# Maxima and reciprocals in PSUM, routing moved, and values by head in the first layer of a two-layer transformer

### What does this kernel compute?

```python
xn = _layernorm(x, axis=-1)
q = einsum('bse,edh->bsdh', xn, Wq) + bq          # E=512, D=16, H=32
k, v = ...                                         # D=16, 8 heads, each repeated 4 times
scores = einsum('bsdh,bseh->bsde', q, k) / sqrt(D) # 16 x 16 per token
attn = softmax(scores)
s = einsum('bsde,bseh->bsdh', attn, v)

# feed-forward of layer 0: the two best of three experts, chosen per batch by its first token
text = mean(abs(xn[:, 307:, :])); vision = mean(abs(xn[:, :307, :]))   # per batch
gate_logits = concat([xn, text / (vision + 1e-8)]) @ gate_w + gate_b
gate_scores = softmax(gate_logits)
top_val, top_idx = top_k(gate_scores, 2)
top_val = top_val / (sum(top_val) + 1e-8)
for i in range(2):
    j = top_idx[:, 0, i]                           # token 0 of the batch decides
    moe = moe + top_val[..., i:i+1] * (act_j(xn @ w1[j] + b1[j]) @ w2[j] + b2[j])
x = x + s * silu(moe)                              # act: tanh, gelu, silu
# layer 1: causal attention with rotary embedding, and a 4-bit quantized feed-forward
```

### What was edited?

The row maxima and the reciprocals of the attention's sums move from SBUF to bank 1 of PSUM. The transposes and projections of a chunk spread over banks 0, 2 and 3 in place of 0 and 1, and the four gatings of a chunk share bank 0. The first batch is weighed and routed ahead of its projections; the second is weighed and routed by VectorE at steps 4 and 6 of the first chunk, with its statistics and magnitudes moved there as well, and TensorE waits for that routing before it transposes the second chunk. The columns of the weights for v (and their bias) are permuted, so that v lies head by head and GpSimd reads it with stride one. Smaller moves: the pieces of x are held elsewhere, some small transfers are issued by another queue, and the second biases are staged in an existing buffer.

```diff
...
         moe = sb("moe", [P, TPC, E])
         pa, pb = sb("pa", [P, D, D, HKV]), sb("pb", [P, D, HKV, D])
         sc, at = sb("sc", [P, D, D]), sb("at", [P, D, D])
-        smax, rsum = sb("smax", [P, D]), sb("rsum", [P, 2, D])
...
         coef, coef2 = sb("coef", [P, TPC, SL]), sb("coef2", [P, TPC, SL])
         bank = ctx.enter_context(nc.psum_tensor("bank", [P, 8, 512], F32))
 
+        smax = bank[:, 1, 0:D]
+        rsum = bank[:, 1, D:3 * D].rearrange("p (u d) -> p u d", u=2)
+        b2f = t0[0:BR, 0]
         qst, w3f = wst[:, WB - 1], flat(wst[:, 1])[:, 0:KT * QKV].rearrange("p (k q) -> p k q", k=KT)
         pa_row = pa[:, :, :, :].rearrange("p a b c -> p (a b c)")
         gwr, junk = pa_row[0:1, 0:E * EXPERTS], pa_row[0:1, E * EXPERTS:(E + 1) * EXPERTS + E - EXPERTS]
-        x3 = pb[:, :, :, :].rearrange("p a b c -> p (a b c)").rearrange("p (t e) -> p t e", t=TPC)
+        magnitude = pb[:, :, :, :].rearrange("p a b c -> p (a b c)").rearrange("p (t e) -> p t e", t=TPC)
         qkv_row = flat(qkv[:, :, :])
         brow, bqr = qkv_row[0:1, 0:QB], qkv_row[0:1, QB:QB + E]
+        v_turned = w3f[:, :, 2 * NB:QB].rearrange("p k (d h) -> p k h d", h=HKV)
...
         def piece(c):
 
-            return (xb[:, 0], xb[:, 1], moe[:, :, :], x3)[c]
+            return (xb[:, 0], xb[:, 1], xb[:, 2], moe[:, :, :])[c]
 
         def piece_in(c):
-            return (xin[0], xin[1], xs_in[0], xs_in[1])[c]
+            return (xin[0], xin[1], xin[2], x3_in)[c]
+
+        def turn_bank(t):
+            return bank[:, (0, 2, 0, 3)[t]]
+
+        def project_bank(t):
+            return bank[:, (0, 2, 3, 0)[t]]
+
+        def router_bank(b):
+            return bank[:, (5, 0)[b]]
 
         block = ctx.enter_context(nc.Block())
...
                 if i > 0:
                     pool.wait_ge(redB, i)
                 a = at[:, :, :].rearrange("p d (o e) -> p d o e", o=1).broadcast_to([P, D, HKV, D])
-                v = qkv[:, t, 2 * NB:3 * NB].rearrange("p (o e h) -> p o h e", o=1, h=HKV).broadcast_to([P, D, HKV, D])
+                v = qkv[:, t, 2 * NB:3 * NB].rearrange("p (o h e) -> p o h e", o=1, h=HKV).broadcast_to([P, D, HKV, D])
                 pool.tensor_tensor(pb[:, :, :, :], a, v, ALU.mult).then_inc(p2_done, 1)
 
             scales(0)
             scales(1)
             pool.wait_ge(w3_hi, 1)
-            pool.tensor_tensor(w3l[:, :, :], w3f, w3h[:, :, :].bitcast(F32), ALU.subtract).then_inc(w3_lo, 1)
+            pool.tensor_tensor(w3l[:, :, 0:2 * NB], w3f[:, :, 0:2 * NB], w3h[:, :, 0:2 * NB].bitcast(F32), ALU.subtract)
+            pool.tensor_tensor(w3l[:, :, 2 * NB:QB].rearrange("p k (h d) -> p k h d", h=HKV), v_turned,
+                               w3h[:, :, 2 * NB:QB].bitcast(F32).rearrange("p k (h d) -> p k h d", h=HKV), ALU.subtract)
+            pool.tensor_tensor(w3l[:, :, QB:], w3f[:, :, QB:], w3h[:, :, QB:].bitcast(F32), ALU.subtract)
+            pool.drain().then_inc(w3_lo, 1)
             scales(2)
-            scales(3)
             pool.wait_ge(lrow_ready, B)
+            pool.wait_ge(w1_ready, 1)
             scores(0, 0)
             low_part_w2(1)
+            scales(3)
+            pool.wait_ge(abs_done, 3 * TPC)
             for c in range(CHUNKS):
                 if c > 0:
                     scores(c, 0)
...
+            act.dma_start(strength[:, :, :], strength_d).then_inc(strength_in, 16)
+            act.wait_ge(consts, 1)
+            act.activation(weighed[:, 0, 0:1], neg_half[:, 0:1], ACT.Abs)
 
             def magnitudes(c):
                 act.wait_ge(piece_in(c), 16)
                 act.wait_ge(mean_done, c + 1)
-                act.drain()
                 for t in range(TPC):
                     k = c * TPC + t
-                    act.activation(bank[:, (2, 3, 6, 7)[t]], piece(c)[:, t], ACT.Abs, bias=nmean[:, k:k + 1],
+                    if c < 2 and t % 2 == 0:
+                        act.drain()
+                    to = (bank[:, 6 + t % 2], bank[:, 6 + t % 2], magnitude[:, t], moe[:, t])[c]
+                    act.activation(to, piece(c)[:, t], ACT.Abs, bias=nmean[:, k:k + 1],
                                    accum_out=abs_sum[:, k:k + 1]).then_inc(abs_done, 1)
...
                 act.wait_ge(moe_ready, c * TPC + t + 1)
                 if c + 1 < CHUNKS:
-                    act.wait_ge(qkv_ready, (c + 1) * TPC + t % 2 + 3)
-                if t >= 2:
-                    act.wait_ge(x1_ready, c * TPC + t - 1)
-                act.activation(bank[:, t % 2], moe[:, t], ACT.Silu).then_inc(gate_ready, 1)
+                    act.wait_ge(qkv_ready, (c + 2) * TPC)
+                if t >= 1:
+                    act.wait_ge(x1_ready, c * TPC + t)
+                act.activation(bank[:, 0], moe[:, t], ACT.Silu).then_inc(gate_ready, 1)
 
             def exponentials(c, t):
...
             magnitudes(0)
             first_token(0)
+            magnitudes(1)
             normalize(0, 0)
             normalize(0, 1)
-            magnitudes(1)
+            high_part_x(0, 0)
             act.wait_ge(q_summed, 1)
-            act.activation(w3h[:, :, :], w3f, ACT.Copy).then_inc(w3_hi, 1)
-            high_part_x(0, 0)
+            act.activation(w3h[:, :, 0:2 * NB], w3f[:, :, 0:2 * NB], ACT.Copy)
+            act.activation(w3h[:, :, 2 * NB:QB].rearrange("p k (h d) -> p k h d", h=HKV), v_turned, ACT.Copy)
+            act.activation(w3h[:, :, QB:], w3f[:, :, QB:], ACT.Copy)
+            act.drain().then_inc(w3_hi, 1)
             normalize(0, 2)
             high_part_x(0, 1)
             normalize(0, 3)
             high_part_x(0, 2)
             high_part_x(0, 3)
-            magnitudes(2)
             first_token(1)
-            magnitudes(3)
             high_part_w(0)
             high_part_w(1)
+            magnitudes(2)
 
             for c in range(CHUNKS):
                 for m in range(NF):
...
                         first_slot(c)
                     if c == 0 and m in (0, 1):
                         high_part_w(2 + m)
+                    if c == 0 and m == 2:
+                        magnitudes(3)
                     if c == 1 and m in (4, 6):
                         high_part_w(4 + (m - 4) // 2)
                     if c == 2 and m in (0, 1):
...
                     dve.drain()
                 dve.drain().then_inc(lrow_ready, 1)
 
-            def route(b):
-
+            def weigh(b):
                 tiles = slice(b * BT, b * BT + BT)
                 dve.wait_ge(abs_done, (b + 1) * BT)
                 dve.wait_ge(rstd_done, 2 * b + 2)
...
                 for k in range(2):
                     dve.tensor_tensor(weighed[:, k, tiles], strength[:, k, tiles], abs_sum[:, tiles], ALU.mult)
                 dve.drain().then_inc(weighed_done, 1)
+
+            def route(b):
+
+                at_bank = router_bank(b)
                 dve.wait_ge(lrow_ps, b + 1)
...
-                dve.tensor_copy(logits0[:, :], bank[:, 5, 2 * BT:2 * BT + EXPERTS])
-                dve.tensor_copy(ge[:, :], bank[:, 5, 2 * BT + 2 * EXPERTS:2 * BT + 3 * EXPERTS])
-                dve.tensor_reduce(means[:, :], bank[:, 5, 0:2 * BT].rearrange("p (k t) -> p k t", k=2), AX.X, ALU.add)
+                dve.tensor_copy(logits0[:, :], at_bank[:, 2 * BT:2 * BT + EXPERTS])
+                dve.tensor_copy(ge[:, :], at_bank[:, 2 * BT + 2 * EXPERTS:2 * BT + 3 * EXPERTS])
+                dve.tensor_reduce(means[:, :], at_bank[:, 0:2 * BT].rearrange("p (k t) -> p k t", k=2), AX.X, ALU.add)
...
             def projected(c, t):
                 i = c * TPC + t
                 dve.wait_ge(qkv_ps, i + 1)
-                dve.tensor_tensor(qkv[:, t], bank[:, t % 2, 0:QKV], bias_row[:, c // 2], ALU.add).then_inc(qkv_ready, 1)
+                dve.tensor_tensor(qkv[:, t], project_bank(t)[:, 0:QKV], bias_row[:, c // 2], ALU.add).then_inc(qkv_ready, 1)
 
             def scores(c, t):
                 dve.wait_ge(p1_done, c * TPC + t + 1)
                 dve.tensor_reduce(sc[:, :, :], pa[:, :, :, :], AX.X, ALU.add).then_inc(redA, 1)
                 dve.drain()
-                dve.tensor_reduce(smax[:, :], sc[:, :, :], AX.X, ALU.max)
-                dve.drain()
-                dve.tensor_tensor(sc[:, :, :], sc[:, :, :], smax[:, :].rearrange("p (d o) -> p d o", o=1).broadcast_to([P, D, D]),
+                dve.tensor_reduce(smax, sc[:, :, :], AX.X, ALU.max)
+                dve.drain()
+                dve.tensor_tensor(sc[:, :, :], sc[:, :, :], smax.rearrange("p (d o) -> p d o", o=1).broadcast_to([P, D, D]),
                                   ALU.subtract).then_inc(sc_ready, 1)
 
             def sums(c, t):
...
 
             def finish(c, t):
                 dve.wait_ge(gate_ready, c * TPC + t + 1)
-                m4 = bank[:, t % 2].rearrange("p (a g) -> p a g", g=G)
+                m4 = bank[:, 0].rearrange("p (a g) -> p a g", g=G)
                 s4 = s_sb[:, t].rearrange("p d (h o) -> p (d h) o", o=1).broadcast_to([P, NB, G])
```

(111 more changed lines are left out.)

### What does the profiler show before the change?

How to read it: one execution, slowest core, us unless ns; L and a number is a source line. 1 busy time by engine, 2 the same in 40 slices (tenths; PEclk the granted TensorE clock), 3 DMA queues, 4 the chain that set the end, 5 groups by cost and what they waited for, 6 DMA issues and landing times. The chain is left out here.

```text
span 1634.0 us, 21148 instructions
## 1 busy us (share of the span) xinstructions
PE 1382.8 (85%) x6642; PEld 947.6 (58%) x6642; DVE 1126.6 (69%) x2489; ACT 617.1 (38%) x856; POOL 357.1 (22%) x385
## 2 busy tenths in 40 slices
PE   3468886974688459999999995999999999999968
PEld 2347574753556347777777763555555555555447
DVE  6898979895554455555545443888888888888337
ACT  3544644352333101111111110166666666666732
POOL 1565546453222100000000000022122122212211
PEclk9789888987698769999999997599999999999979
DMA  6210100002343310001000003111211121120042
GB/s 202 97 52 1 52 26 26 1 26 70 131 162 134 117 40 19 21 19 34 20 20 17 10 0 65 31 30 30 56 35 30 31 59 30 31 48 13 2 150 83
DMA packets 47632, 82.53 MB, mean 51 GB/s; under 512 B 8692, under 2 KB 16196, under 8 KB 47540
## 3 DMA queue, kind: packets, MB, share of 16 engines
q1 hardware_dynamic: 43986, 79.70, 16.8%
q10 hardware_dynamic: 3554, 1.70, 0.4%
HBM read 56.85 MB, written 24.26 MB: 50 GB/s over the span
## 5 line engine op out<-in xcount | busy, mean ns | idle before, releaser
L1608 ACT ACTIVATE f_prob<-f_bank 128x1024 f32<-128x1024 f32 (+3 forms) x384 | 302.1, 811 | 187.1 <-PE f_bank L1705 183.3
L1628 DVE CUSTOM_DVE_ANT_0 f_bank<-f_bank,f_mask 128x128 f32<-128x128 f32 (+3 forms) x512 | 247.5, 504 | 67.4 <-PE f_bank L1687 55.0
L1687 PE MATMUL f_bank<-f_kst,f_qst 96*128 96x512 f32 (+3 forms) x768 | 271.2, 398 | 14.9 <-DMA f_qst<-q_scr 12.8
L1687 PEld LDWEIGHTS f_bank<-f_kst,f_qst 96*128 96x128 f32 x768 | 148.2, 197 | 162.1 <-DVE f_mx L1628 57.6
L1705 PE MATMUL f_bank<-f_qst,f_kst 98*128 98x512 f32 (+3 forms) x768 | 210.2, 357 | 1.2 <-ACT f_prob L1608 1.2
L1576 POOL TENSOR_SCALAR_AFFINE_SELECT f_prob<-f_prob 128x256 f32<-128x256 f32 x256 | 104.5, 409 | 434.2 <-ACT f_prob L1608 430.7
L1631 DVE TENSOR_REDUCE f_mx_first<-f_bank 128x1 f32<-128x512 f32 x256 | 176.0, 687 | 6.0 <-PE f_bank L1687 4.3
L1723 PE MATMUL f_bank<-f_prob,f_vst 128*32 128x512 f32 (+3 forms) x1536 | 164.5, 500 | 1.0 <-ACT f_prob L1608 0.9
L1293 ACT ACTIVATE d_hs<-d_bank 128x512 f32<-128x512 f32 (+1 forms) x44 | 26.3, 599 | 348.3 <-PE d_bank L39 348.3
L37 PE MATMUL d_bank<-xtl,d_wgh 128*128 (+1 forms) x352 | 143.1, 407 | 8.9 <-DMA d_zz<-z_gu_scr 8.9
L1705 PEld LDWEIGHTS f_bank<-f_qst,f_kst 98*128 98x128 f32 x768 | 130.1, 192 | 19.8 <-ACT f_prob L1608 9.3
(11 more groups left out here) (250 smaller groups left out, 2521.3 us busy)
## 6 DMA issues: line engine op xcount, KB each, us to landing
f_qst<-q_scr SPq DMA_DIRECT2D x32, 384.0 KB, 6.3
wst<-L_ffn_w SPq DMA_DIRECT2D x8, 1024.0 KB, 5.4
q_scr<-c_qh SPq DMA_DIRECT2D x32, 256.0 KB
f_kst<-k_scr SPq DMA_DIRECT2D x32, 192.0 KB, 5.3
d_qw<-L_ffn_qweight_gu SPq DMA_DIRECT2D x40, 128.0 KB, 2.6
xb<-L_attn_x SPq DMA_DIRECT2D x4, 1024.0 KB, 6.8
x_d<-xb SPq DMA_DIRECT2D x4, 1024.0 KB, 4.7
c_xb<-x_d SPq DMA_DIRECT2D x4, 1024.0 KB, 7.1
```

Source lines behind the costliest of these rows:

```text
L1608: act.activation(prob[:, c // 2 % 2, c % 2 * 2:c % 2 * 2 + 2, lo:], score_bank[c % 2][:, :, lo:], ACT.Exp, scale=D ** -0.5).then_inc(exp_d ...
L1628: dve.tensor_tensor_reduce(sc, sc, mask[:, CH - w:CH], 1.0, LEAST, ALU.add, ALU.max, mx[:, u, h % 2, h // 2, q:q + 1]).then_inc(spare_free, 1)
L1687: pe.matmul(spare[v][:, 0:w], qst[0:M_ROW, u, h // 2, q * P:q * P + P], kst[0:M_ROW, u, h % 2, at:at + w], start=True, stop=True).then_inc ...
```

### How fast was the old version?

| | |
|---|---|
| measured time, median of 3 | 1634.01 us (1633.08 to 1636.2) |
| the profiled execution | 1635.69 us, span 1634.0 us |
| TensorE matmuls busy, of the span | 1382.8 us (85%) |
| VectorE busy | 1126.6 us (69%) |
| ScalarE busy | 617.1 us (38%) |
| GpSimd busy | 357.1 us (22%) |
| 240 to 330 us: TensorE, VectorE, GpSimd busy, of 90 us | 67.49, 81.03, 46.62 us; granted clock 0.89 |

### What happened to the run time?

The edit saved 2.6% of the run time.

The changed kernel takes 1592.38 us (median of 4 runs, 1591.86 to 1593.8), against 1635.07 us for the kernel before in the same comparison: a ratio of 0.9742 (95% interval 0.9725 to 0.9758), or 42.7 us less. Its profiled span is 1592.1 us. The forecast was 1570 us with a range of 1535 to 1602 us.

The account below looks back on a forecast made before the run. VectorE was taken to set the first layer's pace, late through the held subtraction of the row maximum. Gains of 43 + 18 + 5 - 2 = 64 us gave 1570 us, between 1535 and 1602.

Parts of the forecast that it names:

- The main cause: First layer: GpSimd's SBUF reads hold VectorE's subtraction of the row maximum; maximum in PSUM takes 59 us from VectorE.
- off the path: Values by head: they shorten GpSimd's second product, which was said not to set the time; no gain was counted.
- Three quarters of the waits recovered: First layer: of TensorE's 57.7 us in 12 waits for VectorE's second part of the activations, 43 us come back.
- 18 us of slower matmuls after them: After each of 12 waits about nine matmuls take 0.23 us longer, 24 us; three quarters, 18 us, come back.
- its way to end slower, at 1645 us: Hold moves to the second routing, some fifteen small steps, delaying the second chunk's transposes: about 1645 us; slower, chance 0.03.
- 5 us to moving the first batch's routing ahead: First batch routed earlier, second inside the first chunk: products start some 5 us sooner, nearly the 6.2 us mask wait.
- 5 - 2 us of the forecast: Products starting some 5 us sooner through the moved routing, less 2 us lost by the last four gatings sharing one bank.
- The shared bank at the end: The last four gatings share one bank and lose 2 us.
- forecast of 64 us: Whole gain: 43 us of waits, 18 of matmuls, 5 of earlier start, less 2 for the shared bank.

### Why the forecast had the direction and the range but half as much again as the gain

**The main cause, as forecast.** VectorE sets the pace of the first layer, and what made it late was the subtraction of the row maximum, held while GpSimd worked. Before, it ran 4.09 us on average for 128x256 values, and 0.42 us in every call once the maximum lay in PSUM. When the maxima and reciprocals were put back in SBUF and the values strided again, both together and nothing else, the kernel took 1630.3 us: 37.9 of the 42.7 us were gone, and TensorE's waits for VectorE's split rose from 40.9 to 61.5 us.

The nature of the hold can be read in the kernel before. VectorE sums a tile's products, which lets GpSimd start on the next tile, and then subtracts the maximum:

Timeline of the kernel before, third chunk (start us, us, engine line operation):

```profile
230.44 2.28 DVE L491 TENSOR_REDUCE sc<-pa 128x256 f32<-128x2048 f32 x1
232.81 0.42 DVE L493 TENSOR_REDUCE smax<-sc 128x16 f32<-128x256 f32 x1
232.86 4.56 POOL L207 TENSOR_TENSOR pa<-qkv 128x2048 f32<-128x2048 f32 x1 [2.55 <-DVE sc L491]
233.31 4.39 DVE L495 TENSOR_TENSOR sc<-sc,smax 128x256 f32<-128x256 f32 x1
```

The reduction of one SBUF operand runs in 0.42 us; the subtraction of two, begun at 233.31 us, ends 0.3 us after GpSimd's product does (232.86 + 4.56 = 237.42 us). All sixteen subtractions of that trace end 0.3 us after a GpSimd instruction, and eleven last longer than 0.6 us. The Trainium skill, "SBUF — State Buffer", section "Who interferes with whom", states that a VectorE instruction with two SBUF inputs contends with a GpSimd instruction that reads SBUF, that the loser of the port pair blocks fully, and that with at most one SBUF input, outside the two-port modes, there is no contention. The traces agree: 4.39 us against 0.42 us for the same subtraction, and every long small step has both operands in SBUF. The reciprocals gained less: the scaling by them fell from 762 to 288 ns on average, 7.6 us in all.

**The values by head "off the path": wrong.** The forecast gave no time to the shortening of GpSimd's second product from 5.97 to 4.60 us, as GpSimd had idle time. With this part alone undone the kernel took 1604.0 us, 11.6 us more. GpSimd does not set the end, but its instruction is the length of VectorE's hold. It is also why the parts don't add: undone singly the PSUM operands cost 15.6 us and the values 11.6 us, together 37.9 us. With both undone some subtractions are held behind two or three GpSimd instructions in a row, 11.1 us at the longest; with the shorter product the longest is 4.4 us. This part also decided the range: the forecast's upper end was 1602 us, so without the values, which it had priced at nothing, the time would have come out just outside. That the measured time lies within it is partly luck.

**Three quarters of the waits recovered: too much.** The forecast took back 43 of 57.7 us of TensorE's waits for the split, and 18 us of slower matmuls after them, 61 us in all. The waits fell by 16.8 us only, to 40.9 us. The matmuls gained less still. TensorE's first matmul of each group of three in the first products, before and after (busy us, mean ns, idle before):

```profile
L37 PE MATMUL bank<-xtl,w1h 128*128 128x512 f32 x128 | 59.8, 468 | 63.9 <-DVE al L555 57.7
```

```profile
L37 PE MATMUL bank<-xtl,w1h 128*128 128x512 f32 x128 | 57.7, 451 | 44.4 <-DVE al L583 40.9
```

The 768 matmuls of the first and second products took 330.4 us together before and 325.0 us after, 5.4 us less and not 18 us; the mean granted clock of the span rose only from 0.914 to 0.927.

A good part of what was missing was a hold that moved on. The maximum and minimum of the gates, two steps on four columns each with both operands in SBUF, grew from 1218 and 150 ns to 2216 and 2333 ns, 18.2 us in all. When these steps read at most one operand from SBUF, the kernel took 1573.5 us, 18.9 us less than the changed one, the waits for the split fell to 21.9 us and the same 768 matmuls to 317.6 us. The forecast had named a hold that moves on as its way to end slower, at 1645 us, but looked for it in VectorE's low part of the weights (L403) and in the second routing. Steps of that routing were held (3.78 us for 8 columns, 2.89 us for one), yet the larger move was to the gating. There is a second limit behind the holds: where VectorE adds the two activations of a first product, it waited 3.9 us for ScalarE before and 16.5 us after. What that costs was not separated.

**The routing: a wait overlooked, and two errors that offset.** The forecast gave 5 us to moving the first batch's routing ahead and the second's into the first chunk, as it counted only the 6.2 us that TensorE's first product waits for the masks. It left out a wait of 11.15 us just ahead of it, for the weighed magnitudes of the second batch. The first product started 21.0 us earlier, at 45.1 us in place of 66.1 us. Against that, the first chunk's eight steps took 10.8 us longer, and the second chunk's transposes wait 7.7 us for the result. With the second batch routed ahead of the first chunk again the kernel took 1587.9 us, 4.5 us less than the changed one, about as much as the measurement resolves; small steps of the routing were held for about as long there, so why it is cheaper is open. The earlier routing of the first batch, the banks and the small moves, left alone, brought the kernel to 1626.2 us, some 9 us below the 1635.5 us of before, with the first split 10.4 us earlier; which of them does it was not separated. All of this together is worth about 5 us (9.3 - 4.2 us), near the 5 - 2 us of the forecast, by luck: neither the earlier start nor the longer chunk was foreseen at its size.

**The shared bank at the end: as forecast, by the trace.** From the last split to the last output sum took 12.0 us before and 14.0 us after, the 2 us that were forecast.

In sum: PSUM operands and values by head together 37.9 us, the rest of the change 9.3 us, the placement of the second routing some -4 us. That these make the 42.7 us is no check of them, as each is the difference between one kernel and the next. The forecast of 64 us was too large in the recovered waits and in the matmuls (61 us, where the PSUM operands gave 15.6 us beside the shorter product and 26.4 us beside the longer one), and left out the values.

### What carries over to other kernels?

Where VectorE sets the pace and GpSimd works beside it, look for VectorE steps with both operands in SBUF that last as long as a GpSimd instruction: give them one operand in PSUM (a reduction's result is a good candidate, as it is small), and then read the next two-operand step as well, however few columns it has, because the hold passes to it. The length of a single GpSimd instruction matters even when that engine is mostly idle, since it is what the held step waits for, and such fixes must be priced together. Moving a chain of tiny dependent steps into the loop that VectorE paces did not pay here: the start that it freed came back as a longer first chunk.

### What did the runs show of the hardware that was not expected?

A held VectorE step can stay held through several GpSimd instructions in a row: in the kernel before one subtraction began at 249.12 us and lasted 11.66 us, over the rest of one GpSimd instruction and the whole of two more.

GpSimd's instructions in the kernel before, same stretch:

```profile
245.59 5.92 POOL L216 TENSOR_TENSOR pb<-at,qkv 128x2048 f32<-128x2048 f32 x1 [8.17 <-ACT at L321]
...
251.47 4.60 POOL L198 TENSOR_TENSOR w2l<-wst,w2h 128x2048 fp32r<-128x2048 f32 x1
...
256.03 4.46 POOL L207 TENSOR_TENSOR pa<-qkv 128x2048 f32<-128x2048 f32 x1
```

It ended at 260.78 us, 0.3 us after the last of them (260.49 us). And the price of a hold does not depend on the size of the held step: a step on 4 columns (L551, 4.51 us) waits as long as one on 256.

VectorE does not lose every time. In the changed kernel its low part of the weights was held only until GpSimd's product ended (66.96 + 4.62 = 71.58 us) and then ran:

```profile
66.96 4.62 POOL L231 TENSOR_TENSOR pb<-at,qkv 128x2048 f32<-128x2048 f32 x1
...
70.28 3.47 DVE L428 TENSOR_TENSOR w1l<-wst,w1h 128x2048 fp32r<-128x2048 f32 x1
...
71.54 6.61 POOL L213 TENSOR_TENSOR w2l<-wst,w2h 128x2048 fp32r<-128x2048 f32 x1
```

This time GpSimd's next instruction was the longer one, 6.61 us where the same line took 4.55 us earlier in the trace: about the 2.2 us that VectorE still worked after 71.58 us. What decides whose turn it is, no run shows.
